# Layer 0 of a four-layer model: four places for convolution results, a reordered transfer queue, first rows turned ahead of the last down products, one register per routed block

### Which function is being tuned?

```python
def _L0_attn_ref(x, log_A, B_param, C_param, D_param, log_dt, ln_gamma, ln_beta, W_out, b_out):
    xn = layernorm(x) * ln_gamma + ln_beta
    dt = jnp.exp(log_dt)
    dA = jnp.exp(-jnp.exp(log_A) * dt[:, None])
    dB = B_param * dt[:, None]
    def step(h, u):
        h = dA * h + dB * u[..., None]
        return (h, jnp.einsum('dn,bdn->bd', C_param, h) + D_param * u)
    ...
    return x + jnp.einsum('btd,ed->bte', y, W_out) + b_out

def _L0_ffn_ref(x, ln_scale, ln_bias, gate_w, Wg, Wu, Wd, sWg, sWu, sWd):
    probs = softmax(layernorm(xf) @ gate_w.T)           # 8 experts
    tk_probs, tk_idx = jax.lax.top_k(probs, 2)          # normalized to a sum of 1
    out = swiglu(xf, sWg, sWu, sWd)                     # the shared expert
    for e in range(8):
        out = out + w[:, e:e + 1] * swiglu(xf, Wg[e], Wu[e], Wd[e])
    return out

xn = layernorm(x)
x = x + L0_attn(xn) + L0_ffn(xn)
... # layers 1 to 3
```

### Which lines change?

The places for convolution results become four (two of them in memory that held the expert gate and up weights, free once the weights' low parts are made). In the transfer queue the loads of Toeplitz matrices 4 and 5 and the first two stores move ahead, the row loads are split, and the first four go ahead of the last two stores. The block map and the folding of W_out move on VectorE from behind the last chunk to ahead of the third chunk. TensorE turns the first quad's rows before the down products of the last chunk. The map holds one number for each block instead of two; the second half's columns are reached by a constant offset, and registers are loaded once for each iteration of four quads.

```diff
--- before.py
+++ after.py
@@ -93,6 +93,7 @@
 BLANKS = 6
 QUARTERS = 4
 TW = 4
+YW = 4
 NO_ROW = 2.0 * TOKENS
 XR, YR = 4, 8
 
@@ -160,12 +161,14 @@
     weight = sb("gate_weight", [P, 2, TILES])
     slot_f, slot = sb("slot_f", [P, TILES]), sb("slot", [P, 2, TILES], U32)
     ends = sb("expert_ends", [P, 2, 2, 4 + NE])
-    map_f, expert_map = sb("expert_map_f", [1, BLOCKS]), sb("expert_map", [1, BLOCKS, IT], I32)
+    map_f, expert_map = sb("expert_map_f", [1, BLOCKS]), sb("expert_map", [1, BLOCKS], I32)
     toe = [a.rearrange("p (c t) -> p c t", t=SEQ) for a in (powers_then_toeplitz[:], k.xT[:, 0:TOE],
                                                            k.xT[:, TOE:2 * TOE], shared[:, 0:TOE])]
     yg = [a[:, 0:NCH * CHUNK].rearrange("p (m k t c) -> p m k t c", m=4, k=2, c=DM) for a in (k.xT, shared)]
     yc = sb("conv_chunk", [P, 2, CHUNK])
-    ysb = yc[:].rearrange("p m (n t) -> p m n t", n=2)
+    late_rows = shared[:, TOE + XR // 2 * TPC * SENT:TOE + XR // 2 * TPC * SENT + 2 * CHUNK]
+    ysb = [slots[:, m] for slots in (yc[:].rearrange("p m (n t) -> p m n t", n=2),
+                                     late_rows.rearrange("p (m n t) -> p m n t", m=2, n=2)) for m in range(2)]
     so_far = sb("tokens_so_far", [P, 2, 2, 8 + HT, NE])[:]
     kernel_rows, sums, y_bias = (a[:].rearrange("p t e -> p (t e)") for a in (pr, tmp, second))
     scratch = yc[:].rearrange("p a b -> p (a b)")
@@ -208,7 +211,7 @@
     t_in = [k.sem(f"conv_toeplitz{m}") for m in range(TW)]
     rows_back, folded = k.sem("kernel_rows_back"), k.sem("W_out_folded")
     sums_mm, sums_copied, bias_mm, bias_ready = k.sem("kernel_sums"), k.sem("kernel_sums_copied"), k.sem("beta_out"), k.sem("beta_out_ready")
-    c_mm, y_copied, y_stored = k.sem("conv_mm"), k.sem("conv_y"), [k.sem(f"conv_stored{m}") for m in range(2)]
+    c_mm, y_copied, y_stored = k.sem("conv_mm"), k.sem("conv_y"), [k.sem(f"conv_stored{m}") for m in range(YW)]
     yc_in, o_mm, o_added = [k.sem(f"out_in{m}") for m in range(2)], k.sem("out_mm"), k.sem("out_added")
     gate_mm, up_mm, sg_ready, h_ready = k.sem("ex_gate"), k.sem("ex_up"), k.sem("ex_silu"), k.sem("ex_h")
     down_mm, acc_done = k.sem("ex_down"), k.sem("ex_acc")
@@ -298,10 +301,10 @@
                     sp.dma_start(toe[m][n * TB:n * TB + TB], lagged[n][s]).then_inc(t_in[m], 16)
 
             def store_y(s):
-                m = s % 2
+                m = s % YW
                 sp.wait_ge(y_copied, s + 3)
                 for q in range(2):
-                    sp.dma_start(yv[s, q], ysb[q * TB:q * TB + TB, m]).then_inc(y_stored[m], 16)
+                    sp.dma_start(yv[s, q], ysb[m][q * TB:q * TB + TB]).then_inc(y_stored[m], 16)
 
             def wait_rows(half):
                 for m in range(half * HT // TPC, (half + 1) * HT // TPC):
@@ -321,21 +324,31 @@
             toeplitz(1)
             sp.wait_ge(lo_done, NCH)
             toeplitz(2)
+            sp.wait_ge(c_mm, 1)
+            toeplitz(4)
+            store_y(0)
+            store_y(1)
             sp.wait_ge(w_lo_done, 4)
             toeplitz(3)
+            sp.wait_ge(c_mm, 2)
+            toeplitz(5)
             sp.wait_ge(slots_ready, 2)
             sp.dma_start(kernel_rows, k.kpad[:, 0:SEQ]).then_inc(rows_back, 16)
-            for s in range(STEPS - TW):
+            for s in range(2, STEPS - TW):
                 sp.wait_ge(c_mm, s + 1)
                 toeplitz(s + TW)
                 store_y(s)
-            for s in range(STEPS - TW, STEPS):
+            for s in range(STEPS - TW, STEPS - 2):
                 store_y(s)
             wait_rows(0)
-            for q in range(XR):
+            for q in range(XR // 2):
                 load_rows(q)
-            for m in range(2):
-                sp.wait_ge(y_stored[m], STEPS // 2 * 32)
+            for s in range(STEPS - 2, STEPS):
+                store_y(s)
+            for m in range(YW):
+                sp.wait_ge(y_stored[m], STEPS // YW * 32)
+            for q in range(XR // 2, XR):
+                load_rows(q)
 
             def load_y(c):
                 if c >= 2:
@@ -344,7 +357,7 @@
                     sp.dma_start(yc[:, c % 2, b * SEQ:b * SEQ + SEQ].rearrange("d (i t) -> d i t", i=NB),
                                  y_by_batch[:, 2 * c + b]).then_inc(yc_in[c % 2], 16)
 
-            sp.wait_ge(map_ready, IT)
+            sp.wait_ge(map_ready, 1)
             load_y(0)
             load_y(1)
             arrived, late = k.late[1]
@@ -513,16 +526,18 @@
             for half in range(2):
                 act.activation(kn[:, half, :], k.ps[:, KB[half], 0:SEQ], ACT.Copy).then_inc(k_copied, 1)
 
-            def copy_y(step):
-                a, m = step
-                act.wait_ge(c_mm, a * 2 + m + 1)
-                if not isinstance(a, int) or a >= 1:
-                    act.wait_ge(y_stored[m], a * 32)
+            def copy_y(s):
+                m = s % YW
+                act.wait_ge(c_mm, s + 1)
+                if s >= YW:
+                    act.wait_ge(y_stored[m], s // YW * 32)
+                if s == 2:
+                    act.wait_ge(w_lo_done, 4)
                 for n in range(2):
                     bank = k.ps[:, CB[n], :]
                     back = bass.AP(tensor=bank.tensor, offset=bank.offset + TB - 1,
                                    ap=[list(bank.ap[0]), [TB, CH // 4], [-1, TB]])
-                    ins = act.activation(ysb[:, m, n, :].rearrange("p (g t) -> p g t", t=TB), back, ACT.Copy)
+                    ins = act.activation(ysb[m][:, n, :].rearrange("p (g t) -> p g t", t=TB), back, ACT.Copy)
                 ins.then_inc(y_copied, 1)
 
             def silus(c):
@@ -531,15 +546,11 @@
 
             second_norm(range(TILES // 2, TILES))
             act.wait_ge(slots_ready, 2)
-            for c in range(4):
+            for c in range(NCH):
                 silus(c)
                 if c == 0:
                     high_parts(1)
-                copy_y(of_two(c))
-            with act.Fori(0, NCH // 2 - 2) as i:
-                for m in range(2):
-                    silus(i * 2 + m + 4)
-                    copy_y((i + 2, m))
+                copy_y(c)
 
             def rows_high(quad):
                 a, r = quad
@@ -664,9 +675,9 @@
                 pe.wait_ge(h_ready, made + 2)
                 for t in range(TPC):
                     for it in range(IT):
-                        at = NE * INTER + it * DM if own is None else own[t * IT + it]
+                        at = NE * INTER if own is None else own[t]
                         ins = pe.matmul(k.ps[:, OB[m], t * P:t * P + P], h[:, m, it, t * P:t * P + P],
-                                        wd[:, sl(at, DM)], start=(it == 0), stop=(it == IT - 1), skip_group_check=True)
+                                        wd[:, it * DM:][:, sl(at, DM)], start=(it == 0), stop=(it == IT - 1), skip_group_check=True)
                 ins.then_inc(down_mm, 1)
 
             def shared_down(c, m):
@@ -721,7 +732,7 @@
             pe.wait_ge(w_lo_done, 2)
             pe.wait_ge(wds_in, 16)
             pe.wait_ge(k_copied, 2)
-            for c in range(NCH):
+            for c in range(NCH - 1):
                 gate_up(c)
                 convolve((c // TW, c % TW))
                 if c == 0:
@@ -744,7 +755,7 @@
                     pe.wait_ge(free, n + 1)
                     for b in range(TPC):
                         o, x_hi, x_lo = k.ps[:, bank, b * P:b * P + P], xqh[:, r % 2, b * P:b * P + P], xql[:, r % 2, b * P:b * P + P]
-                        hi, lo = (part[name][:, sl(own[b * IT + it], P)] for part in (w_hi, w_lo))
+                        hi, lo = (part[name][:, it * P:][:, sl(own[b], P)] for part in (w_hi, w_lo))
                         pe.matmul(o, hi, x_hi, start=True, stop=False, skip_group_check=True)
                         pe.matmul(o, hi, x_lo, start=False, stop=False, skip_group_check=True)
                         ins = pe.matmul(o, lo, x_hi, start=False, stop=True, skip_group_check=True)
@@ -753,10 +764,10 @@
             def columns_of(first_quad, quads):
 
                 _, columns = nc.values_load_multi_w_load_instructions(
-                    expert_map[0:1].rearrange("p b i -> p (b i)")[:, sl(first_quad * (TPC * IT), quads * TPC * IT)],
-                    engines=(mybir.EngineType.PE,), min_val=0, max_val=NE * INTER + P,
-                    skip_runtime_bounds_check_because="a count of at most NE ends, times INTER, and a half")
-                return [columns[n * TPC * IT:(n + 1) * TPC * IT] for n in range(quads)]
+                    expert_map[0:1, sl(first_quad * TPC, quads * TPC)],
+                    engines=(mybir.EngineType.PE,), min_val=0, max_val=NE * INTER,
+                    skip_runtime_bounds_check_because="a count of at most NE ends, times INTER")
+                return [columns[n * TPC:(n + 1) * TPC] for n in range(quads)]
 
             def routed_down(quad, own):
                 a, r = quad
@@ -773,14 +784,17 @@
```

(36 more changed lines are left out.)

### What does the profiler show before the change?

How to read it: one execution, slowest core, us unless ns; L and a number is a source line. 1 busy time by engine, 2 the same in 40 slices (tenths; PEclk the granted TensorE clock), 3 DMA queues, 4 the chain that set the end, 5 groups by cost and what they waited for, 6 DMA issues and landing times. The chain is left out here.

```text
span 1108.8 us, 31445 instructions
## 1 busy us (share of the span) xinstructions
PE 984.2 (89%) x11236; PEld 592.4 (53%) x11237; DVE 791.7 (71%) x1434; ACT 642.8 (58%) x1150; POOL 401.5 (36%) x566
## 2 busy tenths in 40 slices
PE   5376898999859999989899999999998699999996
PEld 2265688896434555546645555455545345555442
DVE  9783445553687899937687778787777788998266
ACT  3721244442536777763576576766665367777674
POOL 3177257775055555546000000000000545555312
PEclk9698899999879999999999999999998699999998
DMA  8679534642663333352000000000006633333002
GB/s 273 210 178 246 124 101 130 174 140 68 198 216 92 113 107 112 96 164 77 1 1 1 1 0 0 0 0 0 1 1 211 201 95 105 98 109 91 11 1 77
DMA packets 162690, 106.00 MB, mean 96 GB/s; under 512 B 24084, under 2 KB 156446, under 8 KB 162610
## 3 DMA queue, kind: packets, MB, share of 16 engines
q1 hardware_dynamic: 158002, 96.02, 29.9%
q0 software_dynamic: 4608, 8.93, 2.6%
HBM read 68.66 MB, written 37.29 MB: 96 GB/s over the span
## 5 line engine op out<-in xcount | busy, mean ns | idle before, releaser
L1636 ACT ACTIVATE at_p<-banks 128x512 f32<-128x512 f32 x384 | 222.9, 597 | 87.9 <-PE banks L1505 83.9
L1651 DVE TENSOR_REDUCE at_mx<-banks 128x12 f32<-128x1536 f32 x128 | 224.2, 1758 | 31.3 <-PE banks L1490 29.5
L1441 POOL TENSOR_SCALAR_AFFINE_SELECT at_p<-at_p 128x512 f32<-128x512 f32 x256 | 160.0, 637 | 140.9 <-ACT at_p L1636 134.7
L1505 PE MATMUL banks<-at_qbl,at_kst 128*128 128x512 f16 x384 | 143.6, 391 | 1.5 <-ACT at_p L1636 1.5
L2037 PE MATMUL banks<-f_h_hi,w_hi_h 128*128 128x512 f16 x256 | 97.3, 380 | 4.8 <-DVE f_h_lo L2202 2.7
L2023 POOL TENSOR_TENSOR x_res<-x_res,w_a2bo 128x512 f32<-128x512 f32 x8 | 10.2, 1277 | 251.2 <-DVE ln_z L1956 251.2
L2038 PE MATMUL banks<-f_h_lo,w_hi_h 128*128 128x512 f16 x256 | 97.0, 379 | 0.0
L2039 PE MATMUL banks<-f_h_hi,w_lo_h 128*128 128x512 f16 x256 | 97.0, 379 | 0.0
L1010 DVE TENSOR_TENSOR ex_h_sb<-ex_sg,banks 128x512 f32<-128x512 f32 x56 | 38.2, 687 | 71.6 <-ACT ex_sg L510 46.1
L431 POOL DMA_INDIRECT expert_rows<-xn_tok,slot x64 | 65.9, 1029 | 60.8 <-DVE slot L981 41.7
L1518 PE MATMUL banks<-at_p,at_va 128*32 128x256 f32 x1024 | 81.9, 381 | 0.0
(11 more groups left out here) (427 smaller groups left out, 2370.3 us busy)
## 6 DMA issues: line engine op xcount, KB each, us to landing
at_qst<-at_q_stacked SPq DMA_DIRECT2D x32, 256.0 KB, 3.0
at_ksc<-at_k_stacked SPq DMA_DIRECT2D x32, 256.0 KB, 3.3
at_kst<-at_k_stacked SPq DMA_DIRECT2D x32, 256.0 KB, 2.8
at_qbl<-at_q_stacked SPq DMA_DIRECT2D x128, 64.0 KB, 1.9
expert_rows<-ex_h_sb SPq DMA_DIRECT2D x1, 5760.0 KB, 17.9
gate_up_then_rows<-expert_rows SPq DMA_DIRECT2D x20, 260.0 KB, 2.9
xnT<-kernel_padded SPq DMA_DIRECT2D x8, 512.0 KB
at_qbl<-zero SPq DMA_DIRECT2D x4, 1024.0 KB, 5.9
```

Of the source, the lines that this page charges most:

```text
L1441: pool.affine_select(out=blk, in_=blk, compare_op=ALU.is_ge, fill=0.0, base=0, pattern=[[0, 4], [1, P]], channel_multiplier=-1).then_inc(p ...
L1505: pe.matmul(o, kst[m][:, g, kt * P:kt * P + P], qbl[m][:, g, :, qt * P:qt * P + P], start=True, stop=True).then_inc(t_mm, 1)
L1636: act.activation(dst, k.ps[:, turn_bank(old, g * 3 + n), :].rearrange("p (j q) -> p j q", j=4), ACT.Exp, scale=scale).then_inc(p_ready, 1)
L1651: dve.tensor_reduce(mx[:, batch[1], :, g * 4:g * 4 + 4].rearrange("p n j -> p j n"), k.ps[:, score_banks(batch, g), 0:3 * P].rearrange("p ...
```

### What were the times without the change?

| | before |
|---|---|
| time, median of 3 runs | 1112.76 us (1111.71 to 1116.9) |
| the profiled execution: time, span | 1110.67 us, 1108.8 us |
| mean granted clock of TensorE | 0.957 |
| PE busy, of the span | 984.2 us, 89% |
| DVE | 791.7 us, 71% |
| ACT | 642.8 us, 58% |
| POOL | 401.5 us, 36% |
| transfers over the span | 106.00 MB, 96 GB/s |

### Did it help?

The edit saved 0.57% of the run time.

The changed kernel takes 1107.07 us (median of 5 runs, 1105.22 to 1108.19) where the kernel before takes 1112.76 us (1111.49 to 1116.9): a ratio of 0.9943, 95% interval 0.9921 to 0.9965. That is 5.7 us faster; 12.7 us were forecast. The profiled execution took 1105.22 us, with a span of 1103.4 us.

A forecast was written before the change was run, and what follows sets the result against it. TensorE's sequence was taken to bound the convolution stage and GpSimd's transfers everything after the first expert output; 2.8 + 2.4 + 2 + 4.5 + 1 = 12.7 us saved gave 1100 us, range 1094 to 1107.

The forecast's parts named there:

- 2.8 + 2.4 us from the gap ahead of the fourth convolution: TensorE before the fourth convolution: 2.8 net of the 5.28 us gap, about 2.4 for convolution and down product at higher clock.
- the two later terms: After the convolution stage: 4.5 us at the turn of the first rows, about 1 us from fewer register loads on TensorE.
- the three terms in the convolution stage: On TensorE: 2.8 us from the gap before the fourth convolution, 2.4 from the clock, 2 from the gap inside the fifth.
- The gap inside the fifth convolution falls while transfers crowd; spread over an earlier start they crowd less, 2 us: TensorE's 3.09 us gap inside the fifth convolution: earlier-started transfers should crowd less, saving 2 us with its cold tail.
- the way to a longer time, 1114 us: Crowded queues, late third load or instructions, new gaps like 5.28 and 3.09 us: 1114 us; within 0.5% 0.12, slower 0.04.
- The four places take away the store's wait, and the map costs 2.5 us: Before the fourth convolution: ScalarE's 14.17 us store wait goes; TensorE waits 2.5 us for VectorE's map; net 2.8 of 5.28.
- The turn gives 4.5 us: Turning first rows during the last down products hides most of the 3.39 us gap and keeps the clock up: 4.5 us.
- GpSimd bounds behind the first output, so fewer register loads give about 1 us beyond it: After the first expert output, 147.83 to 270.4 us, GpSimd's transfers bound; fewer TensorE register loads add about 1 us.

### Why was the prediction wrong?

The forecast was 1100 us, by a sum of 12.7 us: 2.8 + 2.4 us from the gap ahead of the fourth convolution, 2 us from the gap inside the fifth, 4.5 us at the turn to the routed rows, 1 us behind the first expert output. Measured were 5.7 us (1107.07 against 1112.76 us), less than half of it and just above the upper end of the range, 1107. The direction was right, and the two later terms gave no less than forecast; the three terms in the convolution stage, 7.2 us together, failed. From its second convolution on the stage was 1.7 us shorter in the profiled executions (56.6 against 58.3 us). **The main cause: inside the fifth convolution TensorE ran out of instructions and stood 3.48 us (before 3.09), since the next block of its program came late behind queued data transfers; the change still issues the load of the last matrix (1 MB) just ahead of that place. With this one load put behind the fifth convolution the wait was 0.34 us and the kernel took 1101.5 us.**

- "The gap inside the fifth convolution falls while transfers crowd; spread over an earlier start they crowd less, 2 us": this step failed. The gap went from 3.09 to 3.48 us, and the down products behind it from 2.76 to 3.78 us at the lower clock. The same megabytes were only issued in another order, and the transfer engines stayed full until 103 to 104 us in both kernels. In the changed kernel they had fallen to two thirds busy (0.67 and 0.65) from 95 to 97 us; then the last matrix's load, issued at 95.03 us when the fourth convolution was done, filled them again. The 16 KiB block of instructions that TensorE needed was transferred from 102.49 to 103.56 us, and the products went on at 105.08. With the loads of the last four matrices cut to an eighth the block came at 96.91 us, the gap was gone, and the kernel took 1099.8 us in its one run; with only the last load later it took 5.6 us less than the changed kernel by the medians, though the intervals overlap a little. That is most of the 7.0 us by which the sum was too large. The prediction had named a late supply of instructions, but only as a part of the way to a longer time, 1114 us.
- "The four places take away the store's wait, and the map costs 2.5 us": the wait of 14.17 us did go, and so did the 5.28 us gap. The map and the folding did take 2.5 us. But what TensorE lost by them was mis-sized: its wait for the third gating grew by 3.2 us (1.40 to 4.57), and the clock fell in it, so that the next down products took 3.75 us instead of 2.02. Of the 2.4 us that were counted for a clock that stays up one step later, 1.7 us were so lost one step earlier. With the map moved behind the seventh chunk the wait was 1.91 us and the products took 2.02 us; the time, 1105.3 us, is not clear of the changed kernel's, and TensorE stood 1.8 us for a block of instructions ahead of the fifth convolution and 3.61 us for the next one inside it.
- "The turn gives 4.5 us": right in size, in part by luck. From the end of the last convolution to the first expert output it was 21.8 us before and 17.2 after, 4.7 us less. The order on TensorE, which the prediction gave as the reason, is not most of it: with the rows turned behind the down products again it was 19.0 us, and the kernel took 1106.7 us. The wait of 3.39 us for the row load was down to 1.07 us there, so 2.3 us of it went without the turn, with the row loads issued earlier, for which the sum had no term; the rest no run took apart.
- "GpSimd bounds behind the first output, so fewer register loads give about 1 us beyond it": right for the changed kernel, not for the kernel before. With 12 scatters of rows moved into GpSimd's idle time the changed kernel took 1099.5 us, 7.5 us less. The same move in the kernel before gained nothing (ratio 1.0023): there GpSimd's last transfer ended 7.3 us after TensorE's last products with the move and without it, so TensorE set the end, by about 2.5 us. That is why the term was 2.7 us and not 1 (119.9 us against 122.6 from the first output to the last). The shorter register loads alone let TensorE end 7.5 us earlier, until GpSimd bound, and the time did not change beyond its interval (ratio 1.0, 0.9978 to 1.0022).
- Not foreseen: the last convolution ended 2.0 us later than before (127.97 against 125.99 us) although the stage behind its second convolution was shorter. The clock rose only after the first down products in the changed kernel's profile (3.78 us, before 2.05), so that its second convolution began 3.6 us later. This is not shown to be the work of the change: other kernels with the same program there show either (2.05 us with the last matrix later, 3.66 with the map moved).

The Trainium skill, page "Perfetto Trace Analysis", section "What 'DMA-bound' means", names the case of GpSimd in the changed kernel: an issuing engine whose track is solid with transfer slices is the limit itself, by the making of its descriptors. The trace agrees that the track is the limit: an output transfer comes each 1.29 us, 0.98 of it busy, while the transfer engines had room (0.48 to 0.65 busy in the four stretches of 20 us from 150 to 230 us). That the time goes into descriptors no run here shows.

### What carries over to other kernels?

As here, an engine's instructions can come late behind data transfers: where a gap has no releaser, compare it with the transfers of the instruction queue, and before counting a gap as gained, look how long the transfer engines stay full behind it. Loads that are not yet needed go to the far side of the next stall. Look for the engine that sets the end of a part and fill its idle time ahead of that part; here 12 transfers moved into 20.9 us of idle GpSimd gave 7.5 us, and nothing in the kernel before, where TensorE ended later still. Small work put on a helper engine ahead of the main engine's input can cost more than its length: here 2.5 us of VectorE's work made TensorE wait 3.2 us longer and lose 1.7 us more at the lower clock.

### What did the runs show of the hardware?

- Full transfer queues hold up TensorE without any semaphore, by way of its instructions: the gap of 1.9 to 3.9 us marked "issue" inside the fifth convolution ended 1.3 to 1.5 us after the transfer of a 16 KiB instruction block, and shrank to 0.34 us or none when transfers of 1 MB or more were taken out of the way. The Trainium skill, page "Runtime: NRT & Kernel Launch", section "Instruction fetch mechanics", says that an engine's program comes through a transfer queue of its own in blocks of 16 KiB (256 instructions) and that this is mostly hidden. The traces agree on the blocks: one of the profile's two instruction queues moved 49 packets, 0.80 MB, and the gaps lie multiples of 256 of TensorE's records apart. They differ on the hiding, by these gaps. A gap of 1.4 to 2.0 us stands inside the first convolution of every kernel and ends 1.25 to 1.5 us after such a block too.
- Executions of the changed kernel and of its variants, with the same program there, granted the higher clock at different times: the first down products took 2.05 us in some and 3.2 to 3.8 us in others, and the second convolution began up to 2.8 us later. The stage behind it differed by 3.0 us between two executions (56.6 and 53.6 us) with the same program. A comparison of single profiles of a stage carries that much uncertainty.
- A load of registers from the block map took 1.64 us in the median before (24 registers for three quads, two numbers for each block) and 1.37 us after (20 registers for five quads), 68 ns a register in both; TensorE's idle time ahead of routed products without a releaser fell from 6.3 us to 4.2 us in all.
